# q, k and V as two 16-bit parts with scales from a bound on x1

### What is the reference?

```python
h = _layernorm(xp @ Wc + bc, g1, be1)
x1 = relu(h) + x                      # x: relu of a plain layernorm
q = (x1 @ Wq).reshape(B, N, H, hd).transpose(0, 2, 1, 3)    # H = 4, hd = 32
k = (x1 @ Wk).reshape(B, N, H, hd).transpose(0, 2, 1, 3)
v = (x1 @ Wv).reshape(B, N, H, hd).transpose(0, 2, 1, 3)
scores = jnp.einsum('bhnd,bhmd->bhnm', q, k) / np.sqrt(hd)
scores = jnp.where(adjacency > 0, scores, -1e9)
attn = jax.nn.softmax(scores, axis=-1)
o = jnp.einsum('bhnm,bhmd->bhnd', attn, v)
o = o.transpose(0, 2, 1, 3).reshape(B, N, D) @ Wo + bo
x2 = _layernorm(x1 + o, g2, be2)
```

### What was edited?

q, k and V are each held as two fp16 parts in place of two fp32r parts (q, k) and three bf16 parts (V). They are scaled by powers of two, and the scale is taken back in the exponential's argument, in the negated row maximum and in Wo. The scales follow from a bound on x1, worked out on VectorE and TensorE in the stage ahead of the attention. The products with V go from five to three, and GpSimd's splitting of V falls away. Hunks that only rename or recount semaphores are cut from the diff.

```diff
@@ -29,6 +29,11 @@
 SCALE = HD ** -0.5
 MASKED = -(2.0 ** 100)
 I, F, G, O = range(4)
+LN_BOUND = 12.0
+assert LN_BOUND ** 2 > D
+F16_TOP = 2.0 ** 15
+LEAST = 2.0 ** -20
+ONE_BIT = 2.0 ** 23 + 1
 Y_SLOTS = 6
 
 
@@ -124,6 +129,11 @@
         W1 = l1_room[:, 14 * D:14 * D + HID]
         W2 = l1_room[:, 14 * D + HID:14 * D + 2 * HID].rearrange("p (j d) -> p j d", j=2)
         bn = sb("bn", [P, TILES, 6])
+        scale3 = sb("scale3", [P, 3])
+        q_scale = sb("q_scale", [P, 1])
+        unscale = sb("unscale", [P, 2])
+        scaled = sem("scaled")
+        bound_mm = sem("bound_mm")
         mo0 = sb("mo0", [P, CHUNKS, 6, CHUNK])
         mean2 = sb("mean2", [P, TILES])
         diff = sb("diff", [P, TILES])
@@ -814,6 +824,16 @@
             x_added = count("x_added")
             x_summed = count("x_summed")
             BANKS = 4
+            PS_BOUND = 4
+            x1_bound = sb("x1_bound", [1, 3, D], F32, ctx)
+            x1_bound_c = sb("x1_bound_c", [P, 1], F32, ctx)
+            abs_w = sb("abs_w", [P, 3 * D], F32, ctx)
+            qkv_bound = sb("qkv_bound", [1, 3], F32, ctx)
+            twice = sb("twice", [P, 3], F32, ctx)
+            ceil2 = sb("ceil2", [P, 3], F32, ctx)
+            halves = sb("halves", [P, 2, 3], F32, ctx)
+            inverse = sb("inverse", [P, 3], F32, ctx)
+            floor2 = sb("floor2", [P, 3], F32, ctx)
 
             def by_dve(unit):
                 return unit % 4 == 0
@@ -884,6 +904,57 @@
                         nc.vector.scalar_tensor_tensor(LT[:], adjT[:], lam[:, 2:3], ident2[:], ALU.mult,
                                                        ALU.subtract).then_inc(lt_made, 1)
 
+                    def bound_x1():
+
+                        dve.wait_ge(l1_loaded, 8 * 16)
+                        for n, r in enumerate((G1, BE1)):
+                            nc.vector.scalar_tensor_tensor(x1_bound[:, n, :], rows[0:1, r, :], -1.0, rows[0:1, r, :],
+                                                           ALU.mult, ALU.max).then_inc(scaled, 1)
+                        wqkv = l1_room[:, 10 * D:13 * D]
+                        nc.vector.scalar_tensor_tensor(abs_w[:], wqkv, -1.0, wqkv, ALU.mult, ALU.max)
+                        dve.wait_ge(scaled, 2)
+                        nc.vector.tensor_scalar(x1_bound[:, 0, :], x1_bound[:, 0, :], 1.0, LN_BOUND, ALU.add,
+                                                ALU.mult).then_inc(scaled, 1)
+                        dve.wait_ge(scaled, 3)
+                        nc.vector.tensor_tensor(x1_bound[:, 2, :], x1_bound[:, 0, :], x1_bound[:, 1, :],
+                                                ALU.add).then_inc(scaled, 1)
+
+                    def bound_column():
+                        dve.wait_ge(bound_mm, 1)
+                        nc.vector.tensor_copy(x1_bound_c[:], ps[:, PS_BOUND, 0:1]).then_inc(scaled, 1)
+
+                    def bound_qkv():
+                        dve.wait_ge(bound_mm, 2)
+                        nc.vector.tensor_reduce(qkv_bound[:], ps[0:1, PS_BOUND, D:4 * D].rearrange(
+                            "p (n d) -> p n d", d=D), AX.X, ALU.max).then_inc(scaled, 1)
+
+                    def power_of_two(x, y, n):
+
+                        dve.wait_ge(scaled, n)
+                        nc.vector.tensor_scalar(halves[:, 0, :], x, ONE_BIT, None, ALU.mult).then_inc(scaled, 1)
+                        dve.wait_ge(scaled, n + 1)
+                        nc.vector.tensor_tensor(halves[:, 1, :], halves[:, 0, :], x, ALU.subtract).then_inc(scaled, 1)
+                        dve.wait_ge(scaled, n + 2)
+                        nc.vector.tensor_tensor(y, halves[:, 0, :], halves[:, 1, :], ALU.subtract).then_inc(scaled, 1)
+                        dve.wait_ge(scaled, n + 3)
+
+                    def make_scales():
+
+
+                        dve.wait_ge(bound_mm, 3)
+                        nc.vector.tensor_scalar(twice[:], ps[:, PS_BOUND + 1, 0:3], 2.0, LEAST, ALU.mult,
+                                                ALU.max).then_inc(scaled, 1)
+                        power_of_two(twice[:], ceil2[:], 7)
+                        nc.vector.reciprocal(inverse[:], ceil2[:]).then_inc(scaled, 1)
+                        nc.vector.tensor_tensor(unscale[:, 0:1], ceil2[:, 0:1], ceil2[:, 1:2], ALU.mult)
+                        nc.vector.tensor_scalar(unscale[:, 1:2], ceil2[:, 2:3], 1.0 / F16_TOP, None,
+                                                ALU.mult).then_inc(scaled, 1)
+                        power_of_two(inverse[:], floor2[:], 12)
+                        nc.vector.tensor_scalar(unscale[:, 0:1], unscale[:, 0:1], F16_TOP ** -2, None, ALU.mult)
+                        nc.vector.tensor_scalar(scale3[:], floor2[:], F16_TOP, None, ALU.mult)
+                        nc.vector.tensor_scalar(q_scale[:], floor2[:, 0:1], SCALE * F16_TOP, None, ALU.mult)
+                        nc.vector.tensor_scalar(Wo, Wo, unscale[:, 1:2], None, ALU.mult).then_inc(scaled, 1)
+
                     nc.vector.tensor_scalar(maskb[:], adj_sb[:], 0.0, MASKED, ALU.is_le, ALU.mult)
                     nc.vector.tensor_copy(identb[:], ident)
                     for unit in range(UNITS):
@@ -895,6 +966,14 @@
                             quotients()
                         if unit == 4:
                             make_lt()
+                        if unit == 7:
+                            bound_x1()
+                        if unit == 9:
+                            bound_column()
+                        if unit == 11:
+                            bound_qkv()
+                        if unit == 13:
+                            make_scales()
                     moments_x(UNITS - 1)
                     dve.wait_ge(bn_made, TILES)
                     layernorm_stats(dve, None, 1)
@@ -937,6 +1016,18 @@
                             pe.wait_ge(eig, 9)
                             nc.tensor.matmul(ps[:, PS_TR, 0:2], ones[:], quotient[:], start=True,
                                              stop=True).then_inc(eig, 1)
+                        if unit == 9:
+                            pe.wait_ge(scaled, 4)
+                            nc.tensor.matmul(ps[:, PS_BOUND, 0:1], x1_bound[:, 2, :], ones[0:1, 0:1], start=True,
+                                             stop=True).then_inc(bound_mm, 1)
+                        if unit == 11:
+                            pe.wait_ge(scaled, 5)
+                            nc.tensor.matmul(ps[0:1, PS_BOUND, D:4 * D], x1_bound_c[:], abs_w[:], start=True,
+                                             stop=True).then_inc(bound_mm, 1)
+                        if unit == 13:
+                            pe.wait_ge(scaled, 6)
+                            nc.tensor.matmul(ps[:, PS_BOUND + 1, 0:3], ones[0:1, :], qkv_bound[:], start=True,
+                                             stop=True).then_inc(bound_mm, 1)
         lstm_ctx.close()
 
 
@@ -955,12 +1046,11 @@
             ve1 = sb("ve1", [P, 2, UT], F32, ctx)
             rs1 = sb("rs1", [P, 2, UT], F32, ctx)
             nm1 = sb("nm1", [P, 2, UT], F32, ctx)
-            q = [sb(f"q_{n}", [P, UW], F32R, ctx) for n in ("hi", "lo")]
-            k_ = [sb(f"k_{n}", [P, UW], F32R, ctx) for n in ("hi", "lo")]
-
-            V3 = sb("V3", [P, 2, 3, UT, HEADS, HD + 1], BF16, ctx)
-            zero = sb("zero", [P, HD], F32, ctx)
-            vrest = sb("vrest", [P, UT, HEADS, HD], F32, ctx)
+            q = [sb(f"q_{n}", [P, UW], F16, ctx) for n in ("hi", "lo")]
+            k_ = [sb(f"k_{n}", [P, UW], F16, ctx) for n in ("hi", "lo")]
+
+            V2 = sb("V2", [P, 2, 2, UT, HEADS, HD + 1], F16, ctx)
+            raw_max = sb("raw_max", [P, 2, HEADS], F32, ctx)
             negmax = sb("negmax", [P, 2, HEADS], F32, ctx)
             prob = sb("prob", [P, 2, HEADS, T], F32, ctx)
             probT = sb("probT", [P, 2, 2, 2 * HEADS, P], F16, ctx)
...
@@ -1059,14 +1148,13 @@
 
                 @block.gpsimd
                 def _(pool):
-                    for c in (*ln_rstd, *zg_made, *zb_made, x1b_made, v_2, v_3, late_sums, rs3_made, zg3_made):
+                    for c in (*ln_rstd, *zg_made, *zb_made, x1b_made, late_sums, rs3_made, zg3_made):
                         c.start(pool)
-                    nc.gpsimd.memset(zero[:], 0.0).then_inc(v_ones, 1)
                     for par in range(2):
-                        for part in range(3):
-                            nc.gpsimd.memset(V3[:, par, part, :, :, HD:HD + 1], float(part == 0)).then_inc(v_ones, 1)
-
-                    pool.wait_ge(v_ones, 7)
+                        for part in range(2):
+                            nc.gpsimd.memset(V2[:, par, part, :, :, HD:HD + 1], float(part == 0)).then_inc(v_ones, 1)
+
+                    pool.wait_ge(v_ones, 4)
                     pool.wait_ge(l1_loaded, 8 * 16)
 
                     def rstd_of(n, unit):
@@ -1093,15 +1181,6 @@
                         pool.wait_ge(y2_out.sem, y2_out.done(unit - 2))
```

(65 more changed lines are left out.)

### Where does the old version spend its time?

The page is one execution under the profiler, slowest core; times in us unless marked ns, Lnnn a source line. Parts: engine busy times, 40 slices in busy tenths (PEclk is TensorE's granted clock), DMA queues, the critical chain, the costliest instruction groups (busy, mean ns, idle before and its releaser), DMA issues.

```text
span 899.8 us, 19572 instructions
## 1 busy us (share of the span) xinstructions
PE 810.6 (90%) x7059; PEld 655.8 (73%) x7059; DVE 656.6 (73%) x1527; ACT 601.8 (67%) x1236; POOL 369.2 (41%) x417
## 2 busy tenths in 40 slices
PE   5999969899999989984499999999999999997993
PEld 4999956677788867763267777788777877775662
DVE  6799849977777776658167777777777777774565
ACT  1677759867566455644277777777787777775675
POOL 5378500000002230007234555566666655553666
PEclk9999989999999999997699999999999999998997
DMA  8000000000000000010000000000000000000012
GB/s 313 2 1 1 1 1 1 0 1 1 1 0 1 1 1 0 1 49 5 0 2 2 3 2 1 0 0 0 0 0 0 0 0 0 1 2 1 25 71 94
DMA packets 5816, 13.13 MB, mean 15 GB/s; under 512 B 896, under 2 KB 2048, under 8 KB 5504
## 3 DMA queue, kind: packets, MB, share of 16 engines
q1 hardware_dynamic: 5760, 12.41, 3.7%
HBM read 8.21 MB, written 4.19 MB: 14 GB/s over the span
## 4 chain that ended last, share of the span: by engine, by line
PE 16%; POOL 13%; ACT 9%; issue 8%; DVE 5%; POOLq 1%; ACTq 0%; DVEq 0%
PE ps L1573 2%; PE ps L1491 2%; PE ps L1512 2%; ACT prob L1226 2%; POOL z L1087 2%; POOL rs L1078 2%; PE ps L1650 2%; PE ps L1546 2%; POOL X L1114 2%; POOL V L1101 2%; POOL x L1089 2%; ACT probT L1235 2%; ACT z L1207 2%; POOL V L1103 1%; PE ps L1640 1%
## 5 line engine op out<-in xcount | busy, mean ns | idle before, releaser
L688 PE MATMUL ps<-Hhi,WX 128*128 128x512 f32 (+2 forms) x460 | 153.1, 398 | 10.3 <-ACT go_l L732 5.7
L1226 ACT ACTIVATE prob<-ps,negmax 128x256 f32<-128x256 f32 x256 | 100.6, 488 | 24.1 <-DVE negmax L1356 24.1
L688 PEld LDWEIGHTS ps<-Hhi,WX 128*128 128x128 f32 x460 | 87.4, 190 | 35.3 <-ACT go_l L732 12.2
L732 ACT ACTIVATE l_room<-ps,bias 128x512 f32<-128x512 f32 (+2 forms) x98 | 65.9, 673 | 64.7 <-PE ps L688 62.6
L1364 DVE TENSOR_TENSOR probT<-ps,probT 128x512 f16<-128x512 f32 x128 | 82.4, 686 | 35.3 <-ACT probT L1235 35.3
L797 POOL TENSOR_TENSOR Hsum<-Hhi,Hlo 128x512 f32<-128x512 f32 x12 | 18.6, 1574 | 200.8 <-DVE Hlo L785 200.8
L1356 DVE TENSOR_REDUCE negmax<-ps 128x4 f32<-128x1024 f32 x64 | 78.2, 1221 | 23.3 <-PE ps L1546 22.5
L688 PE MATMUL ps<-Hlo,WX 128*128 128x512 f32 (+2 forms) x230 | 90.6, 394 | 0.0
L688 PE MATMUL ps<-hhi_l,WH 128*128 128x512 f32 (+2 forms) x256 | 75.3, 396 | 7.1 <-DVE hhi_l L783 7.1
L1573 PEld LDWEIGHTS ps<-V,probT 128*128 128x128 f16 x2560 | 70.9, 96 | 14.0 <-issue 9.0
L1573 PE MATMUL ps<-V,probT 128*128 128x33 bf16 x2560 | 76.1, 178 | 5.3 <-DVE probT L1364 4.3
(11 more groups left out here) (198 smaller groups left out, 2137.0 us busy)
## 6 DMA issues: line engine op xcount, KB each, us to landing
X<-in_x SPq DMA_DIRECT2D x8, 512.0 KB, 7.8
out<-res SPq DMA_DIRECT2D x16, 256.0 KB, 2.0
W_raw<-in_Wih SPq DMA_DIRECT2D x1, 1024.0 KB, 11.9
W_raw<-in_Whh SPq DMA_DIRECT2D x1, 1024.0 KB, 13.2
l_room<-in_rows SPq DMA_DIRECT2D x1, 576.0 KB, 3.4
adjT<-in_adjT SPq DMA_DIRECT2D x1, 256.0 KB, 2.7
adj_sb<-in_adj SPq DMA_DIRECT2D x1, 256.0 KB, 4.0
l_room<-in_W SPq DMA_DIRECT2D x2, 128.0 KB, 3.5
```

What stands on the lines that cost most here:

```text
L688: return nc.tensor.matmul(ps[:, 4 * L + g, 0:N], W[:, w, p - 1, g * P:(g + 1) * P], v, start=start, stop=stop)
L732: a = nc.scalar.activation(buf[dst[g]][:, L, 0:N], ps[:, 4 * L + g, 0:N], ACT.Tanh if g == G else ACT.Sigmoid, bias=bias[:, 4 * (p - 1) + ...
L1226: last = nc.scalar.activation(prob[:, s % 2, h, :], scores(s)[:, h, :], ACT.Exp, bias=negmax[:, s % 2, h:h + 1])
```

### How fast was the old version?

| | |
|---|---|
| time, median of 3 runs | 904.74 us (904.56 to 905.38) |
| profiled execution | 901.64 us, span 899.8 us |
| TensorE matmul (PE) busy | 810.6 us, 90% |
| VectorE (DVE) busy | 656.6 us, 73% |
| ScalarE (ACT) busy | 601.8 us, 67% |
| GpSimd (POOL) busy | 369.2 us, 41% |
| mean granted TensorE clock | 0.964 |

### What was expected?

TensorE was taken to set the attention loop's pace. A loop gain of 5.8 us less 4.8 us for the bound gave 1.0 us, taken as 2.7 since other waits may shrink: 904.74 to 902.0 us, range 893 to 910.

### Faster or slower?

The edit cost 1.4% of the run time.

The changed kernel takes 916.67 us (median of 4 runs, 914.97 to 917.77), the kernel before, beside it, 904.65 us: a ratio of 1.0143, 95% interval 1.0103 to 1.0183. It is 12.0 us slower. The profiled executions are 917.36 us (span 915.6) and 901.64 us (span 899.8). The 15.8 us divide by landmarks of the two traces: the end of the LSTM on VectorE, the start of the first `u` of the attention, and the start of the last statistics of the attention on GpSimd (`nm`, L1081 before, L1169 after).

A forecast was written before the change was run, and what follows sets the result against it.

The forecast's parts named there:

- TensorE sets the pace before, and weighing V gets 0.4 us shorter: Attention loop: TensorE never idle for long; 40 matmuls with V become 24, 0.43 us less per block, mostly lost.
- The sum over the scores' loop: Attention loop: 0.2 us lost at the maximum, 0.36 gained after it, 0.2 from the bubble; 5.8 us less over 16 units.
- The maximum's extra step: Start of the chain ahead of the projection: the row maximum gains a dependent 0.20 us operation, lengthening a unit by 0.2 us.
- strongest case for the other side: Bubble stays, maximum's step paid at four blocks, 0.8 against 0.72 us; bound costs 5 us; 910 us. Slower overall: chance 0.35.
- A bubble ahead of the k weights: TensorE, first k weights: about 0.1 us idle per half score; 16-bit k may close half, 0.2 us a unit.
- The bound costs 4.8 us of serial VectorE time: Stage ahead of the attention: some twenty small operations, three longer ones and handovers to TensorE put 4.8 us on the path.
- the price of 0.20 us for each small operation: Bound's work on VectorE: each of some twenty small operations was taken at about 0.20 us.
- GpSimd's freed V work is off the path: Attention loop: the V work that GpSimd no longer does was claimed to lie off the path; no gain counted.

### Why was the prediction wrong?

The prediction was 902.0 us, in a range of 893 to 910 us; the kernel takes 916.67 us, 12.0 us more than before. The main cause is that the scales, being computed on the chip, are read from SBUF by the exponentials, through a pointer to a column in place of a number. Writing the exponential's scale as a number, with nothing else changed, takes 907.79 us, 8.9 us less. That is the largest single piece, but the pieces overlap: the extra step of the maximum, left out by itself, gives back 7.5 us, and the bound's work costs some 7 us more. Against these stands what the 16-bit parts save.

- **TensorE sets the pace before, and weighing V gets 0.4 us shorter.** Right. TensorE was idle for 2.7 of 220 us before, and a block of weighing went from 1.08 to 0.67 us. With every scale a number, no bound, and LT out of GpSimd's way (LT is a VectorE operation of 128 x 512 in the stage ahead of the attention, not part of the change), the kernel takes 894.82 us, 8.2 us below the kernel before with the same move of LT (903.04 us). The 16-bit parts by themselves are a gain.
- **The sum over the scores' loop: 5.8 us less.** This step failed. A unit was to get 0.36 us shorter; its regular spacing got 0.14 us longer, from 23.21 to 23.35 us. The sum had no term for the pointer that the exponentials and the copies of q, k and V now read. Every one of 256 exponentials went from 488 to 586 ns, ScalarE's busy time in them from 100.6 to 124.4 us, and the copies of q, k and V grew as well (k: 653 to 736 ns on ScalarE, 681 to 741 ns on VectorE). The loop was 407.6 us after against 402.0 before, and 395.5 us once all were numbers. Of the 5.6 us, 2.2 us are in the 15 spacings of the units and 3.0 us behind the last of them, where the granted TensorE clock was 0.84 in place of 0.93. The pointers do not explain that end: it was 51.9 us before, 54.9 us after, and still 54.4 us with all scales as numbers. With them the regular spacing was 22.47 us against 23.21 us before. The Trainium skill, ScalarE: Activation LUTs, section "What ACT_TABLE_LOAD costs", states that each [128,1] pointer operand of an activation adds about 93 ns; the traces agree, with 98 ns after the change and 89 ns for the same pointer in the kernel before.
- **The maximum's extra step costs 0.2 us a unit.** Mis-sized. It is 0.28 us per block, and it lies ahead of the exponentials in each. With it left out, all scales set to 1 and the pointers kept, the kernel takes 909.15 us, 7.5 us less, and a unit 0.44 us less. The prediction's strongest case for the other side priced the step at 0.8 us a unit, which would be 12.8 us in all, and gave 910 us; it lacked the exponentials too.
- **Why both count at once.** Before, TensorE waited 0.6 us in all for exponentials, and the same pointer put into the kernel before costs 0.9 us between the medians (905.54 against 904.62 us, ratio 1.002, interval 0.9997 to 1.0043) and 0.17 us a unit in the trace. The change shortens TensorE's work and lengthens maximum, step and exponential: in one block the chain from maximum to turning runs 3.85 us with TensorE idle for its last 0.78 us. TensorE's wait for exponentials is 18.9 us with both, 9.1 us with the number, 8.1 us without the step. The savings are thus not additive, and neither is "the" cause alone. By the spacing of the units the pointer is the larger, 0.65 us a unit against 0.44; the ratios of the timed runs, 1.0054 and 1.0055, do not tell the two apart.
- **A bubble ahead of the k weights that 16-bit k would halve, 3.2 us.** Wrong. The weights load in 90 in place of 182 ns and the idle time per half score stays at 0.21 us. That 0.1 us of it would close was taken from no row. 16-bit k did help at another place: TensorE's three products of q and k went from 120.6 to 105.7 us, the first of them from 381 to 279 ns each.
- **The bound costs 4.8 us of serial VectorE time.** Right that it is serial, mis-sized. Between two traces in which LT took 1.3 us, the changed one with the exponential's scale as a number and the one before, the stage ahead of the attention is 34.1 us against 27.1 us, so the bound is 7.0 us. The step that failed is the price of 0.20 us for each small operation: three of them took 0.51, 1.03 and 1.13 us during GpSimd's additions, 2.2 us above their own 0.16 us, and 0.13 to 0.17 us with the same work moved behind those. The move gave back only 0.4 us of the stage in the trace, as VectorE then waited for the additions themselves; the median fell by 2.1 us. In the profiled run of the change 2.5 us more came from LT, which has nothing to do with the bound: with the bound left out it even took 6.2 us in the one trace, so that the stage was only 4.6 us shorter there. The loop was 3.3 us longer in the same trace, and the median fell by only 2.9 us (913.82 us).
- **GpSimd's freed V work is off the path.** Nothing measured speaks against it: 38.8 us less of GpSimd's time came with a longer loop. It was not tried by itself.

What stays open: loops of kernels with the same attention code differ by up to 3.3 us between traces (407.6, 408.5, 410.2, 410.9 us), though the regular spacing of their units is 23.35 to 23.39 us, so the difference is in the loop's start and end. Why the end of the loop is longer with 16-bit parts, and how much of that is the lower granted clock, was not tried. How long LT waits in the runs that were not profiled is only inferred, and the granted clock of whole executions goes along with their time: the kernel before took 904.0 to 906.9 us at 0.956 to 0.959, and 899.8 to 904.4 us at 0.963 to 0.966.

### What carries over to other kernels?

A constant that becomes a value computed on the chip changes every instruction that reads it: price the pointer (98 ns here) times the number of small activations before pricing the work that it saves. When work is taken off the engine that sets the pace, list the chain behind it with the new durations; two small additions on that chain gave back 8.9 and 7.5 us here when taken away one at a time, where the first of them cost 0.9 us between the medians in the kernel in which TensorE was full. Look at what GpSimd does while small VectorE operations run, and compare stages and the spacing of the units, not only medians, when an operation can wait by chance.

### What did the runs show of the hardware?

- An exponential of 128 x 256 takes 488 ns with a pointer for the bias and 586 ns with one for the scale as well; in the kernel before, 577 ns.
- VectorE operations that read SBUF alone can wait for a GpSimd addition of 1.25 us to end: LT (128 x 512) took 0.73, 1.3, 3.8 or 6.2 us, and operations on one to three columns up to 1.18 us, where 0.13 to 0.17 us is their own length. Statistics and additions from PSUM in the same stretch kept their durations (0.87 us for four, 0.67 us). The Trainium skill, SBUF — State Buffer, section "SBUF: two separate sides", states that VectorE and GpSimd take a shared pair of ports as an exclusive lock for a whole instruction, VectorE for operations in a two-port mode or with two SBUF inputs. The page adds that two SBUF inputs count only against a GpSimd instruction that reads SBUF, as the additions do. The traces agree for LT and for the operations of 1.03 and 1.18 us, which have two SBUF inputs. Operations of one SBUF input took 0.51 and 1.13 us; in which mode they ran is not seen in the traces.
- LT's lengths of 1.3, 3.8 and 6.2 us are 2.45 us apart, about two GpSimd additions. In the traces with 3.8 and 6.2 us LT ended 0.56 and 0.55 us after the last addition of an unbroken series. In the trace with 1.3 us the series went on behind it. So a waiting VectorE operation can let several additions pass.
- Where TensorE was less busy, its granted clock was lower: at the end of the attention loop it was busy for 15.1 of 20 us at a granted clock of 0.83, behind 20 us of which it was busy for 18.1 us at 1.00. Before the change it was busy for 17.35 of 20 us at 1.00 there, behind 19.7 of 20 us.
